# Splitting the attentions of a merged Trainium2 stage into halves by pairs of head groups

## The chip, the cores and the metric

The kernel is one launch on the 8 cores of one Trainium2 chip. The batch of 16 sequences is cut into 8 shares, two sequences (`b` = 0 and 1) on each core, and no core talks to another. The metric is the device time in microseconds of the slowest core. A core has the engines TensorE (PE; its weight loads are listed as PEld), VectorE (DVE), ScalarE (ACT), GpSimd (POOL) and SyncE (SP). Each runs its own list of instructions in order and waits on semaphores.

## The reference, cut to what matters

```python
# x: 16 x 128 tokens x 128 features; ctx: the same shape; g_*: four gates each
x = x + tanh(g_xattn[0]) * L0_xattn(ln(x), ctx, mask, ...)
x = x + tanh(g_ffn[0])   * L0_moe(ln(x), ...)
x = x + tanh(g_xattn[1]) * L1_xattn(ln(x), ctx, ctx, ...)   # 16 heads of 8
x = x + tanh(g_ffn[1])   * L1_moe(ln(x), ...)
# the merged stage ("chain") computes these four lines:
x = x + tanh(g_xattn[2]) * L2_xattn(ln(x), ctx, ...)        # attention 2
x = x + tanh(g_ffn[2])   * fp8_gemm(bf16(ln(x)), ...)       # fp8 rounding, one product
x = x + tanh(g_xattn[3]) * L3_block(ln(x), ctx, ...)
x = x + tanh(g_ffn[3])   * L3_ffn(ln(x), ...)               # 128 -> 512 -> 128, h rounded to fp8

def L3_block(inputs, ctx):
    a = mha(inputs, inputs, inputs, masked=True)             # attention 3, causal
    a = ln(inputs + a)
    c = mha(ctx, ctx, a, masked=False)                       # attention 4
    c = ln(c + c)
    f = relu(c @ Wf + bf)
    return ln(c + f)

def mha(...):     # 16 heads, head dimension 8, 128 queries, 128 keys
    att = softmax(Q K^T / scale); return (att V) Wo + bo, with relu in L3
```

## The kernel before, in words

The change lies in `chain` (line 1927 on) and in the table `HOME` (line 1901). `chain` is the last stage of the program. It has three attentions (`a` = 2, 3, 4), each for both sequences, and the small steps between them. For each engine a list of calls is written out by hand; the lists of the two sequences are interleaved in it. `HOME` says for every step and sequence which of the 8 PSUM banks it uses. `keep_warm` (line 372) issues matmuls of zeros that nobody reads; the stage has 72 of them.

The 16 heads stand as 4 groups `g` of 4 heads `j`. Of every head, the 8 values of a query are split in high and low parts and laid into a strip of 32 rows, so the 4 heads of a group fill the 128 rows. One attention of one sequence goes so:

- `strips` (L2096): PE transposes the 4 groups with `into_strips` (L2064), 4 matmuls of 128x128 in one-pass float32r (listed at L2067); ACT copies 128x512 to `Qs` (L2377). Attention 3 has its own keys: `key_strips` (L2101), copied at L2381.
- `scores(a, b, n)` (L2106): 8 matmuls with K=32 (L2116). `n` picks heads `j` = 2n, 2n+1 of all four groups, and writes two banks. In attention 3 two matmuls 128x512 (`seed`, L2074) lay the causal mask into the banks first.
- `maxima(a, b, n)` on DVE (L2544): one reduction of 128x1024 from PSUM, written negated into the strips.
- `maxima(a, b)` on PE (L2120): when both reductions of the sequence are done, 4 matmuls bring the strips with the maxima back; ACT copies them to `Qn` (L2385), or DVE (`strip_maxima`, L2552) for sequence 1 of attentions 2 and 4.
- `weights(a, b, n)` (L2125): 8 matmuls with K=32 (L2133), seeds first in attention 3; `exps(a, b, n)` on ACT: two exponentials of 128x512 (L2390).
- `sums(a, b, n)` (L2136): 8 float32 matmuls (L2143, two records each), each with 9 columns of weights (8 values and a one); head `j` writes rows 32j to 32j+8, that is, its own group of columns of the array. A call uses two such groups of columns, 2n and 2n+1. ACT copies 128x512 to `OS` after both calls (L2395).
- `turn` (L2148): 4 transpositions; DVE `normalise`: reciprocal (L2561) and product (L2563); `turn_back` (L2155); ACT copies (L2399); `result` (L2159); DVE `finish` (L2570 in attention 2, L2572 on in 3 and 4).

Between attentions 2 and 3 stand the moments (L2501 to L2505), the root on POOL (L1999), `product_normal` (L2520), `rounding` (9 DVE instructions, L1582 to L1598), `rounded`, `product` on PE and ACT, and `product` on DVE (L2593, L2595), which writes X. After attention 4 come `last_normal`, `first`, `first_moments`, `gate_first`, `add_first`, `second_moments`, `second_normal` (L2520), `hidden`, `second`, `store` and the output DMAs.

The order on each engine is what the lists say. On DVE the order in attention 2 ends with `normalise(2, 0)`, `normalise(2, 1)`, `finish(2, 0)`, `product_moments(0)`, `finish(2, 1)`, `product_moments(1)`, `product_normal(0)`, `rounding(0)`, `product_normal(1)`, `rounding(1)`, `product(0)`, `entry(3, 0)`.

## Time and profile before

| what | value |
|---|---|
| time, median of 3 runs | 217.19 us (216.55 to 234.81) |
| the profiled execution's own time | 215.97 us |
| its span, slowest core (core 0) | 214.2 us |
| spans of the 8 cores | 214.2, 212.2, 212.6, 214.1, 212.6, 212.5, 211.3, 212.7 us |
| mean granted TensorE clock of the 8 cores | 0.976, 1.0, 1.0, 0.976, 1.0, 1.0, 1.0, 0.995 |
| busy share of the span: PE, DVE, ACT, POOL | 89%, 57%, 42%, 26% |
| chain that ended last: PE, DVE, POOL, issue, ACT | 70%, 13%, 5%, 5%, 4% |

The span runs from the first to the last instruction of a core; 1.8 us of the profiled execution's own time lie around it. The page shows core 0. The timelines below are of core 1, where they say so, which kept its clock through the merged stage. A row of a timeline merges neighbouring instructions of one form; its second number is their busy time together.

### The profile page before, as it was taken

How to read it: one execution, taken by the hardware profiler on the slowest of the kernel's cores; microseconds unless marked ns; L12 is line 12 of the kernel's file. 1: busy time of each engine (PE TensorE's matmuls, PEld its weight loads, DVE VectorE, ACT ScalarE, POOL GpSimd, SP SyncE). 2: the span in 40 equal slices, each digit the busy share in tenths (PEclk: the TensorE clock that was granted, in tenths of full speed). 3: DMA queues.
4: the chain of work that ended last, by engine and by line, in shares of the span. 5: the costliest groups of instructions: out<-in, count | busy, mean ns of one | idle time of the engine just before them, and what ended most of it. 6: DMA issues, size and time to landing. Idle time of an engine off the chain costs nothing.

```text
span 214.2 us, 4318 instructions; the slowest of 8 cores (211.3 to 214.2 us)
## 1 busy us (share of the span) xinstructions
PE 191.0 (89%) x1637; PEld 143.4 (67%) x1652; DVE 123.1 (57%) x406; ACT 90.8 (42%) x244; POOL 55.3 (26%) x89
## 2 busy tenths in 40 slices
PE   0799979899999999999999999898799998888782
PEld 0577659699999756747978886665356664665342
DVE  1289992578855666365576424713967216824763
ACT  2049994472323433614244223264154563273321
POOL 2200549597895100021020002000242002101330
PEclk9999999999999999999999999658999999999999
DMA  6999999800000059950000000000000000000000
GB/s 119 293 284 326 325 324 342 302 2 3 2 2 3 0 196 392 275 171 0 0 2 3 2 3 0 3 0 0 0 3 0 3 0 0 3 0 3 2 0 25
DMA packets 3908, 18.27 MB, mean 85 GB/s; under 512 B 816, under 2 KB 1200, under 8 KB 3248
## 3 DMA queue, kind: packets, MB, share of 16 engines
q1 hardware_dynamic: 3744, 16.88, 24.7%
q0 software_dynamic: 144, 1.11, 1.6%
q8 instruction: 13, 0.21, 0.4%
q14 instruction: 7, 0.06, 0.1%
HBM read 17.86 MB, written 0.13 MB: 84 GB/s over the span
## 4 chain that ended last, share of the span: by engine, by line
PE 70%; DVE 13%; POOL 5%; issue 5%; ACT 4%; DMA 2%; POOLq 0%; ACTq 0%; DVEq 0%
PE P L376 9%; PE P L2143 6%; PE P L1045 5%; PE P L2067 3%; PE P L1030 3%; PE P L1032 3%; PE P L1031 3%; POOL experts_ew_low L348 3%; PE P L2133 2%; DVE chain_q_strips L2544 2%; PE P L666 2%; PE P L688 2%; PE P L1775 2%; PE P L676 2%; PE P L1797 2%
## 5 line engine op out<-in xcount | busy, mean ns | idle before, releaser
L376 PE MATMUL P<-zeros 128*128 128x512 bf16 x130 | 36.0, 384 | 0.8 <-issue 0.4
L1999 POOL TENSOR_TENSOR rstd<-chain_ve,minus_half 128x1 f32<-128x1 f32 x14 | 7.8, 559 | 60.3 <-DVE chain_ve L2505 60.2
L376 PEld LDWEIGHTS P<-zeros 128*128 128x128 bf16 x142 | 13.6, 103 | 8.5 <-issue 0.3
L2544 DVE TENSOR_REDUCE chain_q_strips<-P 128x8 fp32r<-128x1024 f32 x12 | 14.2, 1222 | 3.9 <-PE P L2116 3.9
L2390 ACT ACTIVATE chain_PrT<-P 128x512 f32<-128x512 f32 x24 | 12.7, 599 | 7.8 <-PE P L2133 7.7
L1086 ACT ACTIVATE experts_gelu<-P 128x256 f32<-128x256 f32 (+1 forms) x24 | 9.0, 382 | 14.9 <-PE P L1032 10.8
L348 POOL TENSOR_TENSOR experts_ew_low<-ew,experts_ew_high 128x704 fp32r<-128x704 f32 x8 | 14.0, 1754 | 0.6
L1030 PE MATMUL P<-experts_x_high,experts_ew_high 128*128 128x256 f32 (+1 forms) x48 | 14.1, 294 | 0.0
L2143 PE MATMUL P<-chain_PrT,V 128*9 128x128 f32 x192 | 13.6, 315 | 0.1
L1032 PE MATMUL P<-experts_x_low,experts_ew_high 128*128 128x256 f32 (+1 forms) x48 | 13.6, 283 | 0.0
L1031 PE MATMUL P<-experts_x_high,experts_ew_low 128*128 128x256 f32 (+1 forms) x48 | 13.6, 282 | 0.0
L1106 DVE TENSOR_TENSOR experts_hidden<-P,experts_gelu 128x256 f32<-128x256 f32 (+1 forms) x24 | 9.8, 421 | 6.4 <-ACT experts_gelu L1086 6.3
L787 ACT ACTIVATE attn_probs<-attn_probs,attn_minus_max 128x128 f32<-128x128 f32 x32 | 12.4, 401 | 0.0
L1045 PE MATMUL P<-ew,experts_hidden 128*128 128x128 f32 (+1 forms) x96 | 11.9, 275 | 0.1
L1045 PEld LDWEIGHTS P<-ew,experts_hidden 128*128 128x128 f32 (+1 forms) x96 | 11.3, 191 | 0.3 <-issue 0.3
L2143 PEld LDWEIGHTS P<-chain_PrT,V 128*9 128x9 f32 x192 | 9.0, 101 | 3.2 <-ACT chain_PrT L2390 0.5
L2561 DVE RECIPROCAL chain_rec<-P 128x16 f32<-128x16 f32 x6 | 1.5, 254 | 16.3 <-PE P L2150 16.3
L2067 PE MATMUL P<-pack_ones,chain_q_strips 128*128 128x128 f32 x48 | 8.7, 306 | 1.4 <-DVE chain_q_strips L2544 1.1
L1030 PEld LDWEIGHTS P<-experts_x_high,experts_ew_high 128*128 128x128 f32 (+1 forms) x48 | 8.7, 180 | 0.3 <-DVE experts_x_low L1096 0.3
L2067 PEld LDWEIGHTS P<-pack_ones,chain_q_strips 128*128 128x128 f32 x48 | 7.0, 206 | 2.9 <-DVE chain_q_strips L2531 0.9
L1031 PEld LDWEIGHTS P<-experts_x_high,experts_ew_low 128*128 128x128 f32 (+1 forms) x48 | 8.6, 180 | 0.0
L1032 PEld LDWEIGHTS P<-experts_x_low,experts_ew_high 128*128 128x128 f32 (+1 forms) x48 | 8.6, 179 | 0.0
(328 smaller groups left out, 443.2 us busy)
## 6 DMA issues: line engine op xcount, KB each, us to landing
ew<-in_ew SPq DMA_DIRECT2D x8, 544.0 KB, 23.4
ew<-in_ew SPq DMA_DIRECT2D x1, 4096.0 KB, 14.9
pack_router<-in_router SPq DMA_DIRECT2D x1, 1360.0 KB, 25.5
router_pack_expert_bias<-in_expert_bias SPq DMA_DIRECT2D x1, 1280.0 KB, 18.0
pack_ones<-in_ones POOLq DMA_DIRECT2D x1, 1088.0 KB, 13.2
pack_attention<-in_attention SPq DMA_DIRECT2D x1, 1024.0 KB, 18.6
pack_rows<-in_rows SPq DMA_DIRECT2D x1, 861.0 KB, 11.6
pack_last<-in_last SPq DMA_DIRECT2D x1, 576.0 KB, 26.5
```

The source lines that it names most:

```text
L348: g.tensor_tensor(c.ew_low[e % RING][:, :], w, high[:, :].bitcast(F32), ALU.subtract).then_inc(c.split_done, 1)
L376: pe.matmul(bank, c.warm[:, 0:128], c.warm[:, :], start=True, stop=True)
L787: last = s.activation(Pr[u % 3][:, n, :], Pr[u % 3][:, n, :], ACT.Exp, bias=nmx[u][:, n:n + 1], accum_out=tot[u][:, n:n + 1])
L1030: pe.matmul(dst, wh, xh[:, :], start=True, stop=False)
L1031: pe.matmul(dst, wl, xh[:, :], start=False, stop=False)
L1032: last = pe.matmul(dst, wh, xl[:, :], start=False, stop=True)
L1045: last = pe.matmul(down_bank(e)[:, toks(b)], Hd[e % 2][0:rows(f), f, toks(b)], w[0:rows(f), e, at:at + 128], start=(f == 0), stop=(f == LAST))
L1106: v.tensor_tensor(Hd[e % 2][0:rows(f), f, :], up_bank(n)[0:rows(f), NTOK:2 * NTOK], G[n % 2][0:rows(f), :], ALU.mult)\
L2067: last = pe.matmul(dst[:, toks(g)], tile[:, g, :, :, :].rearrange("p j r d -> p (j r d)"), c.identr[:, :], start=True, stop=True)
L2143: last = pe.matmul(bank("sums", a, b)[32 * j:32 * j + DK + 1, toks(g)], c.V[a - 1][:, b, 4 * g + j, :], PrT[b][j][:, g, :], start=True, st ...
L2390: s.activation(PrT[b][2 * n + k][:, :, :].rearrange("p g q -> p (g q)"), pair(f"weights{n}", a, b)[:, k, :], ACT.Exp)\
L2544: last = v.tensor_reduce(where, c.P[:, low:high + 1, :].rearrange("p j (g k) -> p j g k", g=4), AX.X, ALU.max, negate=True)
```

## The change

Every attention of the merged stage is cut the other way. A half `n` is now the pair of groups `g` = 2n, 2n+1 with all four heads, where it was two heads of all four groups.

- `strips`, `key_strips`, `maxima` and `turn` on PE issue 2 matmuls for each half, where one call issued 4; their copies on ACT are two of 128x256, where there was one of 128x512.
- PE's `maxima(a, b, n)` waits for one reduction, where it waited for both. The DVE reductions keep their number and shape.
- `scores` and `weights` have 8 matmuls for each half as before, in two calls of 4 (`scores` and `scores_rest`): heads 0 and 1 first, heads 2 and 3 after PE has waited on its own semaphore `half_way` for the end of the first 4. Other calls may stand between.
- `sums(a, b, n)` has 8 matmuls as before; they now go over all four groups of columns in turn.
- ACT copies the first half of the sums (128x256), DVE the second; `normalise` is two pairs of instructions of half the width. DVE's `strip_maxima` is called no more.
- Banks (`HOME`) and all orders are new; `keep_warm` matmuls in the stage are 71 instead of 72. On DVE, `product(0)` and `entry(3, 0)` stand ahead of `rounding(1)`, and `rounding(0)` ahead of `finish(2, 1)`. In the last steps `normal(1)` and `first(1)` come earlier on PE, and `hidden(1, 0)` comes ahead of `hidden(1, 1)`. The three semaphores of the moments become one.

The diff, cut to its core:

```diff
@@ pe
-        def into_strips(dst, tile):
-            for g in range(4):
+        def into_strips(dst, tile, n):
+            for g in (2 * n, 2 * n + 1):
                 last = pe.matmul(dst[:, toks(g)], tile[:, g, :, :, :].rearrange("p j r d -> p (j r d)"), c.identr[:, :],
                                  start=True, stop=True)
...
-        def strips(a, b):
+        def strips(a, b, n):
             pe.wait_ge(q_low[b], a - 1)
             pe.wait_ge(zeroed[b], a - 1)
-            into_strips(bank("strips", a, b), T[b]).then_inc(z_full[b], 1)
...
         def scores(a, b, n):
-            pe.wait_ge(qs_done[b], a - 1)
+            pe.wait_ge(qs_done[n][b], a - 1)
             if a == 3:
-                pe.wait_ge(ks_done[b], 1)
+                pe.wait_ge(ks_done[n][b], 1)
+                seed(pair(f"scores{n}", a, b), 0)
+            some_scores(a, b, n, 0).then_inc(half_way, 1)
+            begun.append(("scores", a, b, n))
+        def scores_rest(a, b, n):
+            pe.wait_ge(half_way, begun.index(("scores", a, b, n)) + 1)
+            some_scores(a, b, n, 2).then_inc(s_full[n][b], 1)
+        def some_scores(a, b, n, first):
             banks, Ks = pair(f"scores{n}", a, b), c.Ks[a - 1]
+            for k in range(2):
+                for j in (first, first + 1):
+                    g, rows = 2 * n + k, strip(j)
+                    last = pe.matmul(banks[:, j % 2, toks(2 * k + j // 2)], Qs[b][rows, g, :], Ks[rows, g, toks(b)],
+                                     start=a != 3, stop=True, skip_group_check=a == 3)
+            return last
+        def maxima(a, b, n):
+            pe.wait_ge(max_done[n][b], a - 1)
+            into_strips(bank(f"maxima{n}", a, b), T[b], n).then_inc(nm_full[b], 1)
+        def weights(a, b, n):
+            pe.wait_ge(qn_done[n][b], a - 1)
             if a == 3:
-                seed(banks, 0)
-            for g in range(4):
-                for k in range(2):
-                    rows = strip(2 * n + k)
-                    last = pe.matmul(banks[:, k, toks(g)], Qs[b][rows, g, :], Ks[rows, g, toks(b)],
+                seed(pair(f"weights{n}", a, b), 1)
+            some_weights(a, b, n, 0).then_inc(half_way, 1)
+            begun.append(("weights", a, b, n))
+        def weights_rest(a, b, n):
+            pe.wait_ge(half_way, begun.index(("weights", a, b, n)) + 1)
+            some_weights(a, b, n, 2).then_inc(w_full[n][b], 1)
+        def some_weights(a, b, n, first):
+            banks, Ks = pair(f"weights{n}", a, b), c.Ks[a - 1]
+            for k in range(2):
+                for j in (first, first + 1):
+                    g, rows = 2 * n + k, strip(j)
+                    last = pe.matmul(banks[:, j % 2, toks(2 * k + j // 2)], Ks[rows, g, toks(b)], Qn[b][rows, g, :],
                                      start=a != 3, stop=True, skip_group_check=a == 3)
-            last.then_inc(s_full[n][b], 1)
-        def maxima(a, b):
-            for n in range(2):
-                pe.wait_ge(max_done[n][b], a - 1)
-            into_strips(bank("maxima", a, b), T[b]).then_inc(nm_full[b], 1)
-        def weights(a, b, n):
-            pe.wait_ge(qn_done[b], a - 1)
-            banks, Ks = pair(f"weights{n}", a, b), c.Ks[a - 1]
-            if a == 3:
-                seed(banks, 1)
-            for g in range(4):
-                for k in range(2):
-                    rows = strip(2 * n + k)
-                    last = pe.matmul(banks[:, k, toks(g)], Ks[rows, g, toks(b)], Qn[b][rows, g, :],
-                                     start=a != 3, stop=True, skip_group_check=a == 3)
-            last.then_inc(w_full[n][b], 1)
+            return last
         def sums(a, b, n):
-            pe.wait_ge(exp_done[n][b], 2 * (a - 1))
+            pe.wait_ge(exp_done[b], 4 * (a - 2) + 2 * n + 2)
             if a == 3:
                 pe.wait_ge(v_done[b], 1)
-            for g in range(4):
-                for j in (2 * n, 2 * n + 1):
-                    last = pe.matmul(bank("sums", a, b)[32 * j:32 * j + DK + 1, toks(g)], c.V[a - 1][:, b, 4 * g + j, :],
-                                     PrT[b][j][:, g, :], start=True, stop=True)
+            for k in range(2):
+                g = 2 * n + k
+                for j in range(4):
+                    last = pe.matmul(bank(f"sums{n}", a, b)[32 * j:32 * j + DK + 1, toks(g)], c.V[a - 1][:, b, 4 * g + j, :],
+                                     PrT[b][2 * n + j % 2][:, 2 * k + j // 2, :], start=True, stop=True)
             last.then_inc(o_full[b], 1)
-        def turn(a, b):
-            pe.wait_ge(o_taken[b], a - 1)
-            for g in range(4):
-                last = pe.transpose(bank("turn", a, b)[:, toks(g)], OS[b][:, toks(g)], c.ident)
+        def turn(a, b, n):
+            pe.wait_ge(o_taken[n][b], a - 1)
+            for g in (2 * n, 2 * n + 1):
+                last = pe.transpose(bank(f"turn{n}", a, b)[:, toks(g)], OS[b][:, toks(g)], c.ident)
             last.then_inc(t_full[b], 1)
         def turn_back(a, b):
-            pe.wait_ge(on_done[b], a - 1)
+            pe.wait_ge(on_done[b], 2 * (a - 1))
             pe.transpose(bank("result", a, b)[:, 0:128], ON[b][:, :], c.ident).then_inc(ont_full[b], 1)
         def result(a, b):
@@ pe, the order of attention 2
-        strips(2, 0)
-        keep_warm(c, pe, 3, idle)
+        strips(2, 0, 0)
+        keep_warm(c, pe, 1, idle)
+        strips(2, 0, 1)
+        keep_warm(c, pe, 1, idle)
+        scores(2, 0, 0)
+        strips(2, 1, 0)
+        scores_rest(2, 0, 0)
         scores(2, 0, 1)
-        strips(2, 1)
-        scores(2, 0, 0)
-        keep_warm(c, pe, 1, idle)
-        scores(2, 1, 1)
-        pe.wait_ge(max_done[1][0], 1)
         scores(2, 1, 0)
-        maxima(2, 0)
+        scores_rest(2, 0, 1)
+        scores_rest(2, 1, 0)
+        strips(2, 1, 1)
+        maxima(2, 0, 0)
         keep_warm(c, pe, 3, idle)
         weights(2, 0, 0)
+        maxima(2, 0, 1)
+        weights_rest(2, 0, 0)
+        keep_warm(c, pe, 1, idle)
+        pe.wait_ge(qn_done[1][0], 1)
+        scores(2, 1, 1)
+        pe.wait_ge(max_done[0][1], 1)
+        weights(2, 0, 1)
+        scores_rest(2, 1, 1)
+        maxima(2, 1, 0)
+        weights_rest(2, 0, 1)
+        sums(2, 0, 0)
         pe.wait_ge(max_done[1][1], 1)
-        weights(2, 0, 1)
-        maxima(2, 1)
-        sums(2, 0, 0)
         weights(2, 1, 0)
-        pe.wait_ge(exp_done[1][0], 2)
+        maxima(2, 1, 1)
+        weights_rest(2, 1, 0)
+        pe.wait_ge(o_taken[0][0], 1)
+        sums(2, 0, 1)
+        pe.wait_ge(qn_done[1][1], 1)
+        turn(2, 0, 0)
         weights(2, 1, 1)
-        sums(2, 0, 1)
+        turn(2, 0, 1)
+        weights_rest(2, 1, 1)
+        turn_back(2, 0)
         sums(2, 1, 0)
+        result(2, 0)
         sums(2, 1, 1)
-        turn(2, 0)
-        turn(2, 1)
-        turn_back(2, 0)
-        result(2, 0)
+        pe.wait_ge(out_taken[0], 1)
+        turn(2, 1, 0)
+        keep_warm(c, pe, 1, idle)
+        turn(2, 1, 1)
+        keep_warm(c, pe, 2, idle)
         turn_back(2, 1)
+        keep_warm(c, pe, 1, idle)
+        st.passed(pe)
         result(2, 1)
-        keep_warm(c, pe, 12, idle)
-        st.passed(pe)
+        keep_warm(c, pe, 2, idle)
         rounded(0)
...
@@ pe, the order of attention 3 from the last reduction on
+        scores_rest(3, 1, 1)
+        maxima(3, 0, 1)
+        weights_rest(3, 0, 0)
+        maxima(3, 1, 0)
+        keep_warm(c, pe, 1, idle)
         weights(3, 0, 1)
-        maxima(3, 1)
+        pe.wait_ge(qn_done[0][1], 2)
+        maxima(3, 1, 1)
+        weights_rest(3, 0, 1)
+        weights(3, 1, 0)
+        pe.wait_ge(qn_done[1][1], 2)
         sums(3, 0, 0)
+        weights_rest(3, 1, 0)
+        weights(3, 1, 1)
+        turn(3, 0, 0)
+        weights_rest(3, 1, 1)
         sums(3, 0, 1)
-        weights(3, 1, 0)
-        weights(3, 1, 1)
-        turn(3, 0)
+        pe.wait_ge(on_done[0], 3)
         sums(3, 1, 0)
+        turn(3, 0, 1)
+        sums(3, 1, 1)
+        turn(3, 1, 0)
         turn_back(3, 0)
-        sums(3, 1, 1)
+        turn(3, 1, 1)
         result(3, 0)
...
@@ act
-        def strips(a, b):
-            act.wait_ge(z_full[b], a - 1)
-            s.copy(Qs[b][:, :, :].rearrange("p g q -> p (g q)"), bank("strips", a, b)).then_inc(qs_done[b], 1)
...
+        def sums(a, b, n):
+            act.wait_ge(o_full[b], 2 * (a - 2) + n + 1)
+            s.copy(OS[b][:, half(n)], bank(f"sums{n}", a, b)[:, half(n)]).then_inc(o_taken[n][b], 1)
@@ dve
+        def sums(a, b, n):
+            dve.wait_ge(o_full[b], 2 * (a - 2) + n + 1)
+            v.tensor_copy(OS[b][:, half(n)], bank(f"sums{n}", a, b)[:, half(n)]).then_inc(o_taken[n][b], 1)
+        def normalise(a, b, n):
+            heads = slice(8 * n, 8 * n + 8)
+            dve.wait_ge(t_full[b], 2 * (a - 2) + n + 1)
+            got = bank(f"turn{n}", a, b).rearrange("p (h s) -> p h s", s=32)[:, heads, :]
+            v.reciprocal(rec[b][:, heads], got[:, :, DK]).then_inc(rec_done[b], 1)
+            dve.wait_ge(rec_done[b], 2 * (a - 2) + n + 1)
+            v.tensor_tensor(ON[b][:, :].rearrange("p (h d) -> p h d", d=DK)[:, heads, :], got[:, :, 0:DK],
+                            rec[b][:, heads].unsqueeze(2).to_broadcast([128, 8, DK]), ALU.mult).then_inc(on_done[b], 1)
         def finish(a, b):
             dve.wait_ge(out_full[b], a - 1)
@@ dve, the order from attention 2 to attention 3
         lows(2, 1)
+        maxima(2, 0, 0)
         maxima(2, 0, 1)
-        maxima(2, 0, 0)
+        maxima(2, 1, 0)
         maxima(2, 1, 1)
-        maxima(2, 1, 0)
-        strip_maxima(2, 1)
-        normalise(2, 0)
-        normalise(2, 1)
+        sums(2, 0, 1)
+        normalise(2, 0, 0)
+        normalise(2, 0, 1)
         finish(2, 0)
         product_moments(0)
+        sums(2, 1, 1)
+        st.passed(dve)
+        normalise(2, 1, 0)
+        product_normal(0)
+        normalise(2, 1, 1)
+        rounding(0)
         finish(2, 1)
         product_moments(1)
-        st.passed(dve)
-        product_normal(0)
-        rounding(0)
+        product(0)
         product_normal(1)
+        entry(3, 0)
         rounding(1)
-        product(0)
-        entry(3, 0)
-        product(1)
         key_lows(0)
         lows(3, 0)
+        product(1)
         entry(3, 1)
+        maxima(3, 0, 0)
         lows(3, 1)
...
```

## Rows read from the trace of the kernel before

**Rows 1.** Timeline, core 1, attention 2: start us, busy us, engine, line, out<-in.
```profile
134.29 4.67 DVE L2544 TENSOR_REDUCE chain_q_strips<-P 128x8 fp32r<-128x1024 f32 x4 [1.73 <-PE P L2116]
...
139.93 1.05 PE L2143 MATMUL P<-chain_PrT,V 128*9 128x128 f32 x16 [0.25 <-ACT chain_PrT L2390]
...
140.91 0.69 PE L2133 MATMUL P<-chain_Qn,Ks 32*128 32x128 f32 x16
...
144.83 0.58 ACT L2395 COPY chain_OS<-P 128x512 f32<-128x512 f32 x1 [0.67 <-PE P L2143]
...
146.04 0.33 PE L2155 MATMUL P<-pack_first,chain_ON 128*128 128x128 f32 x1
...
147.25 0.35 DVE L2570 SCALAR_TENSOR_TENSOR pack_first<-P,pack_rows,pack_first 128x128 f32<-128x128 f32 x1 [0.51 <-PE P L2159]
```

**Rows 2.** Timeline, core 1, between attentions 2 and 3: ends of the fp8 steps.
```profile
151.24 0.29 DVE L1598 TENSOR_TENSOR chain_xq<-chain_work 128x128 bf16<-128x128 f32 x1
...
153.88 0.35 DVE L2595 SCALAR_TENSOR_TENSOR pack_first<-chain_yb,pack_rows,pack_first 128x128 f32<-128x128 bf16 x1
```

**Rows 3.** Timeline, core 1, attention 3.
```profile
159.72 1.23 DVE L2544 TENSOR_REDUCE chain_q_strips<-P 128x8 fp32r<-128x1024 f32 x1 [0.17 <-PE P L2116]
...
164.12 0.66 PE L2116 MATMUL P<-Ks,chain_Qs 32*128 32x128 f32 x8
...
164.82 1.23 DVE L2544 TENSOR_REDUCE chain_q_strips<-P 128x8 fp32r<-128x1024 f32 x1 [0.67 <-PE P L2116]
...
165.84 0.60 PE L2074 MATMUL P<-later,identb 128*128 128x512 bf16 x2
...
166.38 0.66 PE L2133 MATMUL P<-chain_Qn,Ks 32*128 32x128 f32 x8
...
166.97 0.66 PE L2067 MATMUL P<-pack_ones,chain_q_strips 128*128 128x128 f32 x4
...
167.56 1.70 PE L2143 MATMUL P<-chain_PrT,V 128*9 128x128 f32 x32
...
174.79 0.29 DVE L2572 TENSOR_TENSOR chain_t_out<-P,pack_rows 128x128 f32<-128x128 f32 x1 [2.05 <-PE P L2159]
...
177.89 0.29 DVE L2572 TENSOR_TENSOR chain_t_out<-P,pack_rows 128x128 f32<-128x128 f32 x1 [0.72 <-PE P L2159]
```

**Rows 4.** Timeline, core 1, attention 4 and last steps.
```profile
181.03 3.49 DVE L2544 TENSOR_REDUCE chain_q_strips<-P 128x8 fp32r<-128x1024 f32 x3
...
185.03 1.23 DVE L2544 TENSOR_REDUCE chain_q_strips<-P 128x8 fp32r<-128x1024 f32 x1 [0.52 <-PE P L2116]
...
193.83 0.29 DVE L2572 TENSOR_TENSOR chain_t_out<-P,pack_rows 128x128 f32<-128x128 f32 x1 [2.05 <-PE P L2159]
...
196.87 0.29 DVE L2572 TENSOR_TENSOR chain_t_out<-P,pack_rows 128x128 f32<-128x128 f32 x1 [0.42 <-PE P L2159]
...
205.46 0.34 DVE L2520 TENSOR_SCALAR xn<-pack_first,chain_mv,rstd 128x128 f32<-128x128 f32 x1 [0.66 <-POOL rstd L1999]
```

**Rows 5.** Timeline, core 0, attention 2.
```profile
133.24 4.67 DVE L2544 TENSOR_REDUCE chain_q_strips<-P 128x8 fp32r<-128x1024 f32 x4 [1.73 <-PE P L2116]
...
140.15 1.88 PE L2143 MATMUL P<-chain_PrT,V 128*9 128x128 f32 x16
...
143.03 3.70 PE L2143 MATMUL P<-chain_PrT,V 128*9 128x128 f32 x48
...
149.21 0.35 DVE L2570 SCALAR_TENSOR_TENSOR pack_first<-P,pack_rows,pack_first 128x128 f32<-128x128 f32 x1 [0.51 <-PE P L2159]
```

**Rows 6.** Windows, core 0: busy us (x count) of each engine, then PEclk.
```profile
138.00:142.00 4.00, 3.89 (x40) 2.75 (x40) 0.69 (x1) 2.07 (x4) 0.00 (x0) 0.50 0.02 4
```

**Rows 7.** Timeline, core 0, the attention two stages earlier, same matmul shapes.
```profile
88.24 2.37 PE L1298 MATMUL P<-attn_PrT,V 128*9 128x128 f32 x48
...
90.66 0.37 ACT L1457 COPY attn_OS<-P 128x256 f32<-128x256 f32 x1 [1.15 <-PE P L1298]
90.66 0.43 DVE L1538 COPY attn_OS<-P 128x256 f32<-128x256 f32 x1 [0.56 <-PE P L1298]
```

426 lines of the change are left out of this document (248 added, 178 removed).

## The prediction

> **What bounds the kernel now.** The page's chain of work that ended last is read first: 70% of it is PE, 13% DVE, so PE's list sets the pace and the other engines bind where PE waits for them. The cores come next. Core 0 is the slowest with 214.2 us, but it lost its clock once; core 1 kept it and is the clean one to walk along. Then the timeline of the merged stage, for the points from which the stages can be measured. On core 1 the reductions of attention 2 begin at 134.29 and run back to back for 4.67 us, to 138.96; the first `finish` stands at 147.25 [rows 1]. X of sequence 0 is written from 153.88 to 154.23 [rows 2]. In attention 3 the first reduction starts at 159.72 and the last ends at 166.05; the two `finish` start at 174.79 and 177.89 [rows 3]. In attention 4 these are 181.03, 186.26, 193.83 and 196.87, and the last normalisation starts at 205.46 [rows 4]. The reader is to see two things. The four reductions take 5 to 6.5 us of each attention, and from the end of the last one to the first `finish` there pass another 8.3, 8.7 and 7.6 us, in which DVE has little to do and PE goes through weights, sums and turns with ACT between. The change works on that second stretch.
>
> Core 0 shows what the clock costs: from its first reduction to its first `finish` in attention 2 it needs 149.21 - 133.24 = 15.97 us, core 1 12.96 us; the 3.0 us between them go with a granted clock of 0.50, that is 1.2 GHz, in 138 to 142 us [rows 1, 5, 6].
>
> **The prices.** A full call of 8 `sums` matmuls alone takes 140.91 - 139.93 = 0.98 us to the next call at 2.4 GHz [rows 1]. It uses two of the four groups of columns. Does it go faster over four? Two rows say yes. At 1.2 GHz one call alone is busy for 1.88 us and three neighbouring calls (48 records) for 3.70 [rows 5]; three times 1.88 would be 5.6, so two calls on different columns ran beside each other. At 2.4 GHz the same three calls in the attention two stages earlier are busy for 2.37 us [rows 7]; the third waits for its exponentials there and takes its own 0.98 to 1.05, which leaves 1.3 for the first two, 0.65 each. I take 0.63 for a new call; the ends are 0.49 (half of the call now, all four groups full) and 0.98 (no gain). The same is seen on rows of the array: 16 `weights` matmuls over all four strips are busy 0.69 us [rows 1], 8 over two strips 0.66 [rows 3].
>
> A call of 8 scores or weights takes 0.59 to the next call, a call of 4 into the strips 0.59, the two seeds 0.54 [rows 3]. Half a score call I take at 0.30 (ends 0.30 and 0.59), half a strip or turn call at 0.37 (ends 0.30 and 0.59; a little over half, as the change of the kind of matmul is in it). A reduction starts 0.70 after its 8 scores start [rows 3]; with 4 of them 0.41, and I take the same 0.41 for PE's wait on its own `half_way`. No row has such a wait: between 0, where other work lies between (most places), and 0.70. A copy of 128x256 takes 0.37 on ACT and 0.43 on DVE [rows 7], against 0.58 for 128x512 on ACT [rows 1]: two halves cost 0.16 more in sum, hidden where ACT waits for PE, and the first half is out 0.2 earlier. `normalise` in halves costs DVE 0.4 more a sequence, beside PE's next call.
>
> From weights over strips of rows to whole-array strips and on to sums over groups of columns PE goes at 166.38, 166.97 and 167.56 [rows 3]: two changes of the kind of matmul, and each call still takes no more than 0.59. The change has nearly twice as many such turns. The Trainium skill speaks against them: TensorEngine Tiling (Array Packing), Key Properties, says that going from one tiling mode to another empties the array. By the row the turn is in my 0.37; by that rule at its worst the time would be that of rival 2 below.
>
> **Attention 2.** The order puts `scores(2,1,1)` behind the copy of the second half of the maxima (`qn_done[1][0]`), so the fourth reduction starts after a gap on DVE: by my walk the reductions end 0.8 later, at 139.8. After that PE has weights 0.30, maxima half 0.37, weights rest 0.30, sums 0.63, turn 0.37, weights 0.30, turn 0.37, rest 0.30: 2.94. `turn_back(2,0)` waits until the second half is normalised, some 0.4 more; from `turn_back` to `finish` it is 147.25 - 146.04 = 1.21 [rows 1]. Sum 4.55, where 8.3 passed: all four sums of both sequences stood ahead of the first turn, now the last one stands behind `result(2,0)`. `finish(2,0)` at 144.35: -2.9.
>
> **Between 2 and 3.** From `finish` to the end of the first rounding there are 151.53 - 147.25 = 4.3 us, and from there to X 2.7 [rows 1, 2], in which sequence 1's rounding stands ahead of `product(0)`. It now stands behind, which gives only 0.4, as PE and ACT need most of that time for the product anyway; DVE also has one sums copy (0.43) and two normalisations more in the way, already in the walk. But the second rounding is then ahead of `key_lows(0)` and `lows(3,0)`, and from X to the first reduction 6.3 us pass instead of 159.72 - 154.23 = 5.5: +0.8. Sequence 1's X comes no earlier than now, so here half of the lead of sequence 0 can't be used. Sum +0.4, lead -2.5.
>
> **Attention 3.** The reductions are fed by PE with seeds and half calls, key strips and values between them: 7.5 us from first to last end, now 6.3: +1.2. After the last: maxima 0.37, rest 0.30, seeds and half 0.84, sums 0.63, rest 0.30, seeds and half 0.84, turn 0.37, rest 0.30, sums 0.63, sums 0.63, turn 0.37, sums 0.63, turn 0.37, which is 6.6, and 1.2 to `finish(3,0)`: 7.8 for 8.7, -0.9. Sequence 1 gains more: its turn no longer waits for a copy of all four groups after its sums, and its `finish` follows 1.3 behind instead of 3.1. The next attention begins with both, and I count by the second: -1.5 from the end of attention 2's account to `finish(3,1)`, lead -4.0. From there to the first reduction of attention 4 pass 4.2 us instead of 3.14, since DVE has the moments and queries of both sequences to do and PE four `keep_warm` ahead of the strips: +1.1, lead -2.9.
>
> **Attention 4 and the end.** Reductions 5.4 for 5.2, +0.2. After the last: a wait of 0.25, weights 0.30, maxima 0.37, rest 0.30, sums 0.63, weights 0.30, 0.11 of the wait on its own, rest 0.30, sums 0.63, turn 0.37, sums 0.63, turn 0.37, sums 0.63, turn 0.37 and 1.2: 6.7 for 7.6, -0.9. The last steps are a chain over DVE, POOL, PE and ACT of both sequences; `finish(4,1)` follows 1.3 instead of 3.0 behind [rows 4], and with `first(1)` earlier the 11.6 us to the last normalisation become 11.0: -0.6. The steps after that stay. The semaphores made one, and the POOL order (`gate_rows` moved up, 1.2 us in an idle stretch), cost nothing: POOL is at 26%. No DMA moves but the two stores at the end.
>
> **The sum.** -2.9 + 0.4 - 1.5 + 1.1 + 0.2 - 0.9 - 0.6 = -4.2 us. Against the profiled execution: 215.97 - 4.2 = 211.8. The median shown is 1.2 above that execution; the forecast stands against the median, 217.19 - 4.2 = 213.0. That is 1.9%, and 2% (4.3 us, 212.85) is about what a measurement of this kernel can tell from no change. That core 0 lost its clock and core 1 didn't, I leave as it is: the slowest core after is one that loses it once too. The forecast's own range is 211.5 to 214.5.
>
> **Rivals.** (1) *The sums aren't faster over four groups of columns.* Ten of the twelve calls lie on the path (2 in attention 2, 4 and 4): +3.5, so 216.5. For it: no row has one call over four groups. Against: the 3.70 us of [rows 5]. (2) *Every half call keeps the price of a whole one.* Twelve half calls of strips or turns on the path, 0.22 each, +2.6: 215.6. For it: the 0.59 contains a change of mode now [rows 3] and it isn't known how much. Against: 0.59 for 4 leaves room for little but the matmuls. (3) *The other side: PE's clock falls in more attentions.* PE's list has more waits (24 on its own semaphore alone). The place is attentions 3 and 4 of the slowest core; the price is the 3.0 us of core 0 against core 1 for each stretch at 1.2 GHz [rows 1, 5]. One more such stretch leaves -1.2, two more make +1.8: 219.0. It decides from the second. For it: two of eight cores fell in attention 2 though the order is the same on all. Against: fewer microseconds with PE waiting for the sums of both sequences. (4) *Better than forecast*: sums at 0.49 on ten calls, -1.4 more: 211.6, and less if no core loses its clock. That the change doesn't do what it says is no rival: the orders are written out, and the halves are in the code.
>
> **How the numbers follow.** Forecast 0.50, rival 1 0.13, rival 2 0.17, rival 3 0.08, rival 4 0.12. Faster by over 2% are rival 4 and a little under half of the forecast: 0.35. Slower by over 2% (over 221.5) is half of rival 3 and mishaps that no row shows: 0.05. Within 2%: 0.60. The range, 210.2 to 217.6, takes in rivals 1, 2 and 4 and leaves out rival 3 and the ends.
>
> **What would show it.** In the profile after: a `sums` call in about 0.6 us to the next call (0.98: rival 1); 4 strips matmuls in two calls with other work between, 0.37 each (0.59: rival 2); the first `finish` of attention 2 about 10.1 us after the first reduction on a core with full clock, now 13.0; the first reduction of attention 3 12.9 us after that `finish`, now 12.5; the two `finish` of attentions 3 and 4 1.3 us apart, now 3; the last normalisation 67.0 us after the first reduction, now 71.2. The granted clock of each core in the three attentions decides rival 3. The forecast is wrong if the walk to the last normalisation is not 3 us shorter on a core with full clock.

## Result and the profile after

The changed kernel takes 222.75 us (median of 4 runs, 222.58 to 222.9) and the kernel before 216.87 (median of 4): a ratio of 1.0295, 95% interval 1.0256 to 1.0334. It is slower; 213.0 us were forecast. In some executions the cores of one die show a lower clock for long and the time is some per cent longer (234.81 us in one of the kernel before): the medians here are over all executions, the ratios leave such ones out.

The view by core comes first: span and mean granted TensorE clock of each core of the changed kernel.

```profile
core 0: 217.2 us, clock 0.945
...
core 3: 218.7 us, clock 0.945
core 4: 215.9 us, clock 0.965
core 5: 221.0 us, clock 0.927
core 6: 215.8 us, clock 0.965
```

Before, six cores had full clock from attention 2 to the last normalisation and two lost it once. Now no core has it throughout. The timeline gives the stretches; R is the first reduction of an attention, F0 and F1 its two `finish`, SN the last normalisation.

| stretch | before, full clock | after, full clock | forecast | measured | after, clock lost |
|---|---|---|---|---|---|
| R2 to F0 | 12.96 | 10.73 (cores 4, 6) | -2.9 | -2.2 | 12.75 to 15.05 (six cores) |
| F0 to R3 | 12.47 | 12.59 | +0.4 | +0.1 | 12.7 to 13.0 |
| R3 to F1 | 18.17 | 17.30 | -1.5 | -0.9 | none |
| F1 to R4 | 3.14 | 3.97 | +1.1 | +0.8 | none |
| R4 to F0 | 12.80 | on no core | -0.7 | | 18.6 to 20.1 (eight cores) |
| F0 to SN | 11.63 | 10.70 | -0.6 | -0.9 | none |

Each of the five stretches that a core ran at full clock comes within 0.7 us of its forecast: -3.1 us in sum, where their forecasts add up to -3.5. Timeline of core 4, attention 2 (full clock), beside [rows 1]:

```profile
135.18 3.49 DVE L2665 TENSOR_REDUCE chain_q_strips<-P 128x8 fp32r<-128x1024 f32 x3 [1.91 <-PE P L2135]
139.90 1.23 DVE L2665 TENSOR_REDUCE chain_q_strips<-P 128x8 fp32r<-128x1024 f32 x1 [1.23 <-PE P L2135]
...
142.28 0.62 PE L2170 MATMUL P<-chain_PrT,V 128*9 128x128 f32 x16
142.84 0.44 PE L2177 MATMUL P<-pack_first,chain_OS 128*128 128x128 f32 x2
143.20 0.44 PE L2159 MATMUL P<-chain_Qn,Ks 32*128 32x128 f32 x4
...
144.57 0.33 PE L2182 MATMUL P<-pack_first,chain_ON 128*128 128x128 f32 x1 [0.20 <-DVE chain_ON L2690]
...
145.91 0.35 DVE L2697 SCALAR_TENSOR_TENSOR pack_first<-P,pack_rows,pack_first 128x128 f32<-128x128 f32 x1 [1.39 <-PE P L2186]
```

A `sums` call takes 142.84 - 142.28 = 0.56 to the next call, where it took 0.98; a half turn 0.36. From the end of the last reduction to `finish` there pass 145.91 - 141.13 = 4.8 us for 8.3 (walk: 4.55). The reductions take 5.95 for 4.67 (walk: 5.5), since DVE idles 1.23 us ahead of the fourth. In attention 3 of core 4, against [rows 3], the two `finish` are 1.35 apart (in attention 4 they are 1.20 to 1.35 apart); the last row is its last normalisation:

```profile
174.45 0.28 DVE L2699 TENSOR_TENSOR chain_t_out<-P,pack_rows 128x128 f32<-128x128 f32 x1
...
175.80 0.29 DVE L2699 TENSOR_TENSOR chain_t_out<-P,pack_rows 128x128 f32<-128x128 f32 x1
...
209.09 0.34 DVE L2641 TENSOR_SCALAR xn<-pack_first,chain_mv,rstd 128x128 f32<-128x128 f32 x1 [0.66 <-POOL rstd L2010]
```

Attention 4 is where the time is lost. Timeline of core 5, the slowest, beside [rows 4]:

```profile
183.49 1.23 DVE L2665 TENSOR_REDUCE chain_q_strips<-P 128x8 fp32r<-128x1024 f32 x1
...
183.70 0.44 PE L2135 MATMUL P<-Ks,chain_Qs 32*128 32x128 f32 x4
...
187.38 1.23 DVE L2665 TENSOR_REDUCE chain_q_strips<-P 128x8 fp32r<-128x1024 f32 x1 [1.23 <-PE P L2135]
...
187.75 0.69 PE L2159 MATMUL P<-chain_Qn,Ks 32*128 32x128 f32 x4
...
190.15 1.23 DVE L2665 TENSOR_REDUCE chain_q_strips<-P 128x8 fp32r<-128x1024 f32 x1 [1.55 <-PE P L2135]
...
197.59 1.04 PE L2170 MATMUL P<-chain_PrT,V 128*9 128x128 f32 x16
...
203.53 0.29 DVE L2699 TENSOR_TENSOR chain_t_out<-P,pack_rows 128x128 f32<-128x128 f32 x1
```

Half calls go from 0.44 to 0.69 us and the sums from 0.62 to 1.04 behind 185.5. The windows of the same core say what changed there (width; busy time of PE, its weight loads, DVE, ACT and POOL; then the granted clock, DMA share and GB/s):

```profile
183.50:185.50 2.00, 2.00 (x16) 1.36 (x15) 1.80 (x2) 0.59 (x2) 0.00 (x0) 1.00 0.00 0
185.50:202.50 17.00, 16.94 (x132) 10.62 (x133) 4.84 (x10) 6.64 (x15) 0.00 (x0) 0.50 0.01 2
```

PE is busy for 2.00 of 2.00 us when the clock falls to 0.50 (1.2 GHz), and for 16.94 of the 17 us that it stays there. On all cores of the changed kernel PE was busy for 1.75 to 2.00 of the 2.00 us ahead of each fall in attentions 2 and 4. In the kernel before it was 1.61 ahead of core 0's fall in attention 2. So in the changed kernel the clock falls with little or no waiting of PE, which rival 3 had held to be the cause.

From R2 to the last output core 5 needs 84.15 us, core 0 of the kernel before 78.30: 5.85 us more, about the difference of the medians (5.88). The two profiled executions differ by 6.9, as core 5 also comes to its R2 1.0 us later than core 0 did (R2 stands at 133.2 to 134.7 us on the cores before and at 133.4 to 135.2 after). The 5.85 are -0.9 in attention 2 (both lost their clock there), +0.4 from there to R3, -0.9 in attention 3, +0.8 from there to R4, **+7.2 in attention 4**, and -0.9 at the end.

### The profile page after: what moved, and what is told of

Read it like the earlier page. It is cut to its first block, busy times and chain, and to the rows that moved or that the text cites. A ratio compares the mean times of both kernels' runs of the same rounds, so it can differ in the third digit from the quotient of the medians.

```text
span 221.0 us, 4370 instructions; the slowest of 8 cores (215.8 to 221.0 us)
## 1 busy us (share of the span) xinstructions
PE 203.9 (92%) x1651; PEld 147.4 (67%) x1651; DVE 125.2 (57%) x422; ACT 93.1 (42%) x260; POOL 55.6 (25%) x89
## 4 chain that ended last, share of the span: by engine, by line
PE 76%; DVE 11%; POOL 5%; issue 3%; DMA 2%; ACT 1%; POOLq 0%; DVEq 0%; ACTq 0%
PE P L376 10%; PE P L2159 6%; PE P L1045 5%; PE P L2078 5%; PE P L2170 4%; PE P L2135 3%; PE P L1030 3%; PE P L1032 3%; PE P L1031 3%; POOL experts_ew_low L348 2%; PE P L2177 2%; PE P L666 2%; PE P L676 2%; PE P L688 2%; PE P L1775 2%
## 5 line engine op out<-in xcount | busy, mean ns | idle before, releaser
L376 PE MATMUL P<-zeros 128*128 128x512 bf16 x141 | 41.7, 390 | 0.0
L2483 ACT ACTIVATE chain_PrT<-P 128x512 f32<-128x512 f32 x24 | 13.3, 598 | 5.1 <-PE P L2159 5.1
L2159 PEld LDWEIGHTS P<-chain_Qn,Ks 32*128 32x128 f32 x96 | 10.0, 256 | 6.8 <-issue 5.3
L2159 PE MATMUL P<-chain_Qn,Ks 32*128 32x128 f32 x96 | 13.9, 379 | 0.1
L1045 PE MATMUL P<-ew,experts_hidden 128*128 128x128 f32 (+1 forms) x96 | 11.9, 275 | 0.1
L2078 PE MATMUL P<-pack_ones,chain_q_strips 128*128 128x128 f32 x48 | 11.5, 334 | 0.1
L2170 PE MATMUL P<-chain_PrT,V 128*9 128x128 f32 x192 | 10.7, 364 | 0.0
L2135 PE MATMUL P<-Ks,chain_Qs 32*128 32x128 f32 x96 | 9.9, 330 | 0.1
L2078 PEld LDWEIGHTS P<-pack_ones,chain_q_strips 128*128 128x128 f32 x48 | 8.4, 219 | 2.4 <-ACT LT L2441 0.5
L2135 PEld LDWEIGHTS P<-Ks,chain_Qs 32*128 32x128 f32 x96 | 7.0, 213 | 4.2 <-issue 2.5
L2479 ACT CAST chain_Qn<-P 128x256 fp32r<-128x256 f32 x12 | 4.5, 373 | 12.1 <-PE P L2078 12.1
## 6 DMA issues: line engine op xcount, KB each, us to landing
ew<-in_ew SPq DMA_DIRECT2D x1, 4096.0 KB, 15.2
```

The costliest lines, as they stand in the source:

```text
L376: pe.matmul(bank, c.warm[:, 0:128], c.warm[:, :], start=True, stop=True)
L1045: last = pe.matmul(down_bank(e)[:, toks(b)], Hd[e % 2][0:rows(f), f, toks(b)], w[0:rows(f), e, at:at + 128], start=(f == 0), stop=(f == LAST))
L2078: last = pe.matmul(dst[:, toks(g)], tile[:, g, :, :, :].rearrange("p j r d -> p (j r d)"), c.identr[:, :], start=True, stop=True)
L2135: last = pe.matmul(banks[:, j % 2, toks(2 * k + j // 2)], Qs[b][rows, g, :], Ks[rows, g, toks(b)], start=a != 3, stop=True, skip_group_che ...
L2159: last = pe.matmul(banks[:, j % 2, toks(2 * k + j // 2)], Ks[rows, g, toks(b)], Qn[b][rows, g, :], start=a != 3, stop=True, skip_group_che ...
L2170: last = pe.matmul(bank(f"sums{n}", a, b)[32 * j:32 * j + DK + 1, toks(g)], c.V[a - 1][:, b, 4 * g + j, :], PrT[b][2 * n + j % 2][:, 2 * k ...
```

## The experiments

All twelve are run beside the kernel before, at 215.9 to 216.75 us. The times with a star are of one execution each, and have no interval. "Fell" counts the cores of the profiled execution whose clock fell within R2 to F0 and within R4 to F0. A zero is one `keep_warm` matmul, some 0.21 us.

| kernel | median us | fell in 2, in 4 | R4 to F0, us |
|---|---|---|---|
| before | 216.9 | 2, 0 | 12.80 |
| changed | 222.75 | 6, 8 | 18.6 to 20.1 |
| e1 changed, 8 zeros in attention 4 | 225.45 | 7, 7 | 15.30 kept, 22.2 to 22.5 |
| e2 the same in 2 and 4 | 228.02 | 3, 7 | 15.30 kept, 21.0 to 23.6 |
| e3 before, no zeros in 4 | 221.92* | 4, 8 | 17.3 to 18.8 |
| e4 changed, sums by head | 223.07* | 8, 8 | 19.9 to 20.2 |
| e5 changed, 21 zeros in 4 | 224.81* | 7, 0 | 17.67 |
| e6 changed, 8 zeros early in 4 | 221.19* | 7, 6 | 14.33 kept, 15.8 to 18.3 |
| e7 before, new last steps | 217.82 | 3, 0 | 12.80 |
| e8 changed, calls of 4 not woven | 226.24 | 7, 8 | 20.0 to 22.4 |
| e9 before, 4 zeros in 2 | 215.64 | 0, 0 | 12.80 |
| e10 changed, 7 zeros in 2, 11 in 4 | 223.72 | 2, 1 | 15.09 kept |
| e11 as e5, zeros over 32 rows | 228.94* | 7, 8 | 20.7 to 23.7 |
| e12 before, zeros of 4 over 32 rows | 223.13* | 1, 8 | 19.6 to 19.8 |

**e1 and e2: zeros in the changed kernel.** One `keep_warm(c, pe, 1, idle)` ahead of each `scores_rest` and `weights_rest` of attention 4 (e1), of 2 and 4 (e2):

```
+        keep_warm(c, pe, 1, idle)
         scores_rest(4, 0, 0)
```

> The changed kernel with one more keep_warm matmul ahead of each of the 8 scores_rest and weights_rest calls of attention 4 (8 more matmuls of zeros, about 0.21 us each at full clock). Theory C (the time is lost because TensorE's clock falls to 1.2 GHz in attention 4): the granted clock from the first reduction of attention 4 to its first finish goes from 0.59-0.66 to near 1.00 on most cores, and these 18.6 to 20.1 us become 13 to 14.5; total 216 to 218 us. Theory W (the order in halves has longer waits in attention 4 whatever the clock): the stretch stays above 17 us, and the total is no lower than 222.

> The same in attentions 2 and 4 (16 more matmuls of zeros). Theory C: no core falls to 1.2 GHz in either, attention 2 from its first reduction to its first finish takes 11 to 12.5 us on all cores (10.7 on the two cores of the changed kernel that kept the clock, 12.8 to 15.1 on the six others), attention 4 takes 13 to 14.5, total 213 to 216 us, under the kernel before. Theory W: attention 2 gets 1 to 2 us longer on the cores that kept the clock, attention 4 stays above 17, total 222 to 225.

e1 is 1.0429 of before (1.0328 to 1.0530), e2 1.0555 (1.0495 to 1.0614): their medians lie above the change's, though e1's interval still touches the change's 1.0256 to 1.0334. Theory C's forecast for both was wrong, as eight zeros didn't hold the clock of attention 4 on seven cores. But one program gave both cases side by side: core 3 of e1 and core 7 of e2 kept the clock and needed 15.30 us (13 to 14.5 had been expected at full clock), where the others needed 22.2 to 22.5 in e1 and 21.0 to 23.6 in e2. The clock alone is worth some 7 us in this stretch. In attention 2 of e2 it is 12.30 on five cores and 16.5 on three.

**e3: the zeros of the kernel before.** The 11 zeros between `queries(4, 1)` and `turn(4, 1)` are taken out.

```
         queries(4, 1)
-        keep_warm(c, pe, 2, idle)
         scores(4, 0, 1)
```

> The kernel before with the 11 keep_warm matmuls of attention 4 between its first queries and its last turn left out. If the clock depends on the zeros wherever they are missing, and not on the halves as such: the clock falls to 1.2 GHz in attention 4 on most cores, and the 12.80 us from first reduction to first finish become 15 to 17; total 219 to 222. If the whole calls of 8 matmuls keep the clock by themselves: clock 1.00, the stretch stays at 11.5 to 12.8, and the total at 214 to 217.

The old attention 4 loses its clock on all eight cores too, and 12.80 us become 17.3 to 18.8 (15 to 17 expected). Here the missing zeros also leave PE idle: on core 1 it was busy for 0.95 of the 2.00 us ahead of the fall. e12 tells the two apart. The full clock that the forecast took as given hung on 11 matmuls whose output nobody reads.

**e4: order of the sums.** `for j in range(4)` outside, `for k in range(2)` inside.

> The changed kernel with the 8 matmuls of each sums call in the order head by head, so that neighbours use the same group of columns. If the overlap of the four groups of columns is what takes a call from 0.98 to 0.56 us: a call takes 0.8 to 1.0 us again at full clock, and the total rises by 1 to 3 us. If it is the issue alone that sets a call: 0.56 us and no change. Should the shorter calls be what lets the clock fall, cores keep it in attention 2 where they lost it.

R3 to F1 is 17.42 us for 17.30, a call busy for 0.65 us for 0.62. With all four groups of columns in use the order of the eight matmuls is worth 0.03 a call. The 0.8 to 1.0 us of the first theory don't come. The calls stayed short and the clock fell in attention 2 on all eight cores, so the question whether short calls let it fall isn't answered here.

**e5 and e6: how many zeros, and where.** e6 raises four `keep_warm` calls between `scores(4,0,0)` and `weights(4,0,0)` from 1 to 3; e5 has e1's and 13 more up to `sums(4,0,0)`.

> The changed kernel with 21 more keep_warm matmuls of zeros in attention 4: one before each scores_rest and weights_rest (the 8 of the earlier run) and one more at each keep_warm from scores(4,0,0) up to sums(4,0,0), 13 places' worth. From attention 4's first reduction to its first finish, 8 more zeros took 22.2 to 22.5 us on the seven cores whose clock fell, and 15.30 on the one that kept it. Theory N (it is a matter of how much PE is fed): with 13 more, most cores keep full clock, and the stretch takes 15.3 to 18 us on them; the whole 219 to 222. Theory T (feeding zeros between calls does not hold the clock; each zero matmul is only more work): the clock falls on 6 to 8 cores and the stretch takes 23 to 26 us; the whole 227 to 230.

> The changed kernel with two more zeros at each of the four keep_warm(1) that stand between scores(4,0,0) and weights(4,0,0): 8 more, as many as in the earlier run, but all while DVE reduces, which PE waits for there. Theory N (how much PE is fed matters, wherever): as the earlier run, one or no core keeps the clock, 22.2 to 22.5 us from first reduction to first finish, the whole 225. Theory P (it matters that the zeros stand where PE is idle, ahead of the fall, which comes 1.3 to 4 us after the first reduction): four or more cores keep full clock, and the stretch takes 14 to 15.5 us there, the whole 217 to 220 by the cores that keep it.

In e5 all eight cores keep the clock in attention 4, in 17.67 us, so theory T fails. Windows, e5, core 3:

```profile
179.31:196.99 17.68, 17.52 (x167) 9.73 (x165) 7.23 (x15) 7.48 (x17) 0.00 (x0) 1.00 0.01 2
```

The whole is still 224.81, because 18 of the zeros lie in the stretch and attention 2 fell on seven cores (16.6 us on the slowest). In e6 two cores keep the clock all through attention 4, the other six lose it 8 to 10.5 us after R4, later than in the changed kernel (1.3 to 4 us): the early zeros held it, and on six cores it falls some time after they end. Neither theory's count of cores came true, but P's direction did. e6 core 4 shows attention 4 at full clock with six zeros more between R4 and F0:

```profile
181.18 1.23 DVE L2665 TENSOR_REDUCE chain_q_strips<-P 128x8 fp32r<-128x1024 f32 x1 [0.55 <-PE P L2135]
183.03 1.23 DVE L2665 TENSOR_REDUCE chain_q_strips<-P 128x8 fp32r<-128x1024 f32 x1 [0.63 <-PE P L2135]
185.23 1.23 DVE L2665 TENSOR_REDUCE chain_q_strips<-P 128x8 fp32r<-128x1024 f32 x1 [0.97 <-PE P L2135]
187.26 1.23 DVE L2665 TENSOR_REDUCE chain_q_strips<-P 128x8 fp32r<-128x1024 f32 x1 [0.81 <-PE P L2135]
...
195.51 0.28 DVE L2699 TENSOR_TENSOR chain_t_out<-P,pack_rows 128x128 f32<-128x128 f32 x1
```

From the last reduction's end to `finish` 195.51 - 188.49 = 7.0 us pass (7.6 before, forecast 6.7). The reductions take 7.3 us, where 5.2 was measured before and 5.4 forecast; six zeros are at most 1.3 to 1.5 of that. At full clock and without zeros the stretch is an estimate: 17.67 with 18 zeros and 15.30 with 7 give 0.215 each and 13.8 without any; 15.09 with 9 (e10) and 14.33 with 6 give 0.25 each and 12.8. So 12.8 to 13.8, at best level with before, where 12.1 was forecast.

**e7: the last steps alone.** The kernel before with the new orders behind the last `finish`:

```
-        keep_warm(c, pe, 5, idle)
         normal(1)
-        keep_warm(c, pe, 1, idle)
+        keep_warm(c, pe, 2, idle)
         first(1)
         first_back(1)
-        keep_warm(c, pe, 5, idle)
+        keep_warm(c, pe, 9, idle)
```

and the DVE, POOL and bank orders that go with it.

> The kernel before with nothing of the change but the new orders after the last finish (normal(1) and first(1) earlier on PE with their keep_warm calls, last_normal(1) and gain(1) ahead of first(0) on DVE, keep(1) ahead of root(6,0) on POOL, the banks of these steps). Attention's clock should stay as before: nothing ahead of attention 4's end is touched. Theory C (the change's loss lies in the granted clock of attentions 2 and 4): from the first finish of attention 4 to the last normalisation 11.0 to 11.3 us (11.63 before, 10.70 in the changed kernel, where the second finish also comes 1.7 us earlier), the rest as before; median 216.1 to 216.5 beside 216.8, ratio 0.997 to 0.999. Rival: the new end moves the pressure on PE back so that the clock falls in attention 4 too: that stretch over 17 us, median over 220.

Both were wrong: 1.0077 (1.0037 to 1.0117), and attention 4 kept its clock on every core. The clock falls behind it, at 200.3 to 202.3 us on all eight. Windows, e7, core 0:

```profile
197.08:199.08 2.00, 1.03 (x4) 0.45 (x4) 1.20 (x6) 0.51 (x2) 0.63 (x2) 1.00 0.00 0
...
201.00:206.00 5.00, 4.54 (x13) 1.92 (x13) 3.21 (x14) 0.37 (x1) 1.91 (x4) 0.50 0.00 2
```

F0 to SN is 11.9 to 12.2 us for 11.63, and SN to the end 4.5 to 5.9 for 4.13. In the changed kernel the same steps run at full clock. From the second `finish` to SN it takes 9.35 us there and 8.59 before, so the 0.9 that it gains from the first `finish` comes wholly from the second standing 1.35 behind instead of 3.04. Why the same steps keep the clock there and lose it here, the traces suggest. e7 takes away the five zeros ahead of `normal(1)`, but its input comes no earlier, as the second `finish` still stands 3.04 behind: PE idles 0.89 us ahead of `normal(1)` and is busy for 1.03 of 2.00 us (the first row), 3.3 to 1.3 us ahead of core 0's fall. In the kernel before the zeros stand there (1.57 and 1.37 of 2.00 behind the second `finish`), and in the changed kernel `normal(1)` doesn't wait (1.68 and 1.64 in the same steps). No run put zeros back to test it.

**e8: calls of four side by side.** Each `_rest` of attention 4 directly behind its first half:

```
         scores(4, 0, 0)
+        scores_rest(4, 0, 0)
         keep_warm(c, pe, 1, idle)
-        scores_rest(4, 0, 0)
```

> The changed kernel with each scores_rest and weights_rest of attention 4 directly behind its first half, so that no strips, maxima or zeros stand between them; the number of matmuls is the same. PE then waits for the first half to be written before it goes on, which the calls between had covered. Theory S (the split calls woven into each other are what slows attention 4, through the late feeding of DVE's third and fourth reduction): DVE's idle time ahead of these, 1.2 us each, falls under 0.7, and the stretch from first reduction to first finish falls by 1 us or more from 18.6 to 20.1 us, even at the low clock. Theory C (the clock decides, whatever the order): the clock falls on 7 or 8 cores, the stretch stays at 18.5 to 21 us, median 221.5 to 224.5.

1.0466 (1.0384 to 1.0547). On core 5, whose clock fell only at 182.8, the four reductions take 5.9 us:

```profile
178.69 1.23 DVE L2665 TENSOR_REDUCE chain_q_strips<-P 128x8 fp32r<-128x1024 f32 x1
180.09 1.23 DVE L2665 TENSOR_REDUCE chain_q_strips<-P 128x8 fp32r<-128x1024 f32 x1 [0.18 <-PE P L2135]
181.94 1.23 DVE L2665 TENSOR_REDUCE chain_q_strips<-P 128x8 fp32r<-128x1024 f32 x1 [0.63 <-PE P L2135]
183.36 1.23 DVE L2665 TENSOR_REDUCE chain_q_strips<-P 128x8 fp32r<-128x1024 f32 x1 [0.19 <-PE P L2135]
```

DVE's gaps closed as theory S has it, and the stretch still grew, to 20.0 to 22.4 us, at the low clock on every core. The clock decides, though not "whatever the order": this order is 1 to 2 us worse at it, which fits PE's uncovered waits on its own first halves; that wasn't measured by itself.

**e9: the kernel before with its two slow cores mended.**

```
         scores(2, 1, 0)
+        keep_warm(c, pe, 2, idle)
         maxima(2, 0)
```

and one each ahead of `maxima(2, 1)` and `sums(2, 0, 0)`.

> The kernel before with four more keep_warm matmuls of zeros in attention 2, where PE waits there anyway: two ahead of maxima(2,0) (0.39 us of idle time), one ahead of maxima(2,1) and one ahead of sums(2,0,0) (0.25 us of idle time). In the kernel before, two of eight cores lost PE's full clock in attention 2 and took 15.97 us from first reduction to first finish, the others 12.96; these two cores were the slowest of the execution. Theory C (a stretch at half clock costs 3 us in attention 2, and zeros in PE's gaps hold the clock): no core falls in attention 2, 13.0 to 13.3 us on all, and the median of the whole is 214.3 to 215.5 beside 216.2, ratio 0.991 to 0.997. Rival (the fall of those cores comes from what ran ahead of attention 2, so zeros within it change nothing): one to three cores still fall, 16 us there, median 216.2 to 217.0.

No core falls in attention 2 of the profiled execution: 12.96 us on all eight, spans 210.8 to 212.6 us, where the slowest had 214.2. The four zeros lie in PE's idle time and cost nothing:

```profile
core 0: 211.5 us, clock 1.000
...
core 3: 212.4 us, clock 1.000
core 4: 212.6 us, clock 0.996
```

The median over runs is 215.64 beside 216.0, 0.9968 (0.9935 to 1.0001): the smallest of all medians here, but its interval touches 1, so the whole isn't shown to be faster. Single executions, listed by core, still gave spans of 214.4 us at a mean clock of 0.996 and 216.0 at 0.992, so the slowest core isn't set by attention 2's clock in each of them.

**e10: the change at full clock.** Seven zeros in attention 2, eleven in attention 4.

> The changed kernel with 7 more keep_warm matmuls of zeros in attention 2 (one each ahead of scores_rest(2,0,0), scores(2,0,1), scores_rest(2,0,1), maxima(2,0,0), weights_rest(2,0,0), scores_rest(2,1,1), sums(2,0,0)) and 11 in attention 4 (the 8 of the run with zeros ahead of the weights, and one each ahead of weights(4,0,1), weights(4,1,0) and sums(4,0,0)). Theory C (the whole loss of the change is the granted clock): six or more cores keep full clock in both stretches; attention 2 then takes 12.0 to 12.3 us from first reduction to first finish and attention 4 14.5 to 15.2, the other stretches as in the changed kernel; from R2 at 134.5 the last output ends near 211, and the median is 215.0 to 217.5, ratio 0.995 to 1.006: the change brought level with the kernel before, its shorter steps spent on zeros. If the clock still falls in attention 2 on more than two cores (as with 16 zeros spread over both, where three of eight fell), the median is 218 to 220. Rival (halves cost more than they give even at full clock): stretches at full clock longer than these, above 12.5 and 16 us.

On six of eight cores the clock holds through both; there R2 to F0 is 12.43 us, R4 to F0 15.09 and the spans 212.9 to 214.0:

```profile
core 3: 213.4 us, clock 0.997
core 4: 212.9 us, clock 0.996
core 5: 213.2 us, clock 0.996
```

From R2 to the last output such a core needs 76.7 us, one of the kernel before at full clock 75.3. Theory C's forecast for the whole (215.0 to 217.5) failed: six executions took 219.01 to 237.12 us, 223.72 in the median, and no interval can be given. In the shortest, 219.01, one core fell; in the other five several cores did. On the cores that kept the clock C's numbers nearly hold (12.43 where 12.0 to 12.3 was expected, 15.09 within 14.5 to 15.2). But the zeros that keep the clock (1.7 us in attention 2, 0.4 ahead of R4 and some 2 behind it) cost more than the halves save, 2.5 us in all if attention 4 is taken at 13.3.

**e11 and e12: what about the zeros holds the clock.** Same number, place and columns, but 32 rows of the array for 128:

```
-        pe.matmul(bank, c.warm[:, 0:128], c.warm[:, :], start=True, stop=True)
+        pe.matmul(bank[0:128, :], c.warm[0:32, 0:128], c.warm[0:32, :], start=True, stop=True)
```

> The changed kernel with 21 more matmuls of zeros in attention 4 at the places of the run that kept full clock on all eight cores there, but each over 32 rows of the array instead of 128 (same 512 columns, same bank). In the changed kernel PE is busy without a gap (2.00 of 2.00 us) when the clock falls in attention 4. Theory R (what is at work on the array holds the clock, not that PE is busy): the clock falls on six or more cores, 26 to 30 us from first reduction to first finish, the whole over 229. Theory G (the zeros hold it because they fill PE's time, whatever their shape): all cores keep it, 17.4 to 18.0 us (17.66 with the full ones).

> The kernel before with the 11 keep_warm matmuls of attention 4 (from queries(4,1) to turn(4,1)) over 32 rows of the array instead of 128, number and places as they are. Without any of them the clock fell on all eight cores, 17.3 to 18.8 us from first reduction to first finish. Theory R (what is at work on the array holds the clock): it falls again on most cores, 17 to 20 us, the whole 220 to 223. Theory G (PE's time filled is enough): it falls on none, 12.80 us, the whole 216.

With 128 rows the clock fell in attention 4 on none of eight cores in e5 and in the kernel before; with 32 rows it fell on all eight in both. Theory G is ruled out, and R has what it forecast but for the time of e11, 26 to 30, which was too high: 20.7 to 23.7. Two things bound this: e11 and e12 are one execution each, and some of the small zeros of e11 run beside scores on other rows. The 228.94 us of e11 aren't attention 4's alone, as its slowest core fell in attention 3 too and took 21.34 us from R3 to F1, where the others took 17.31. Windows of the kernel before and of e12, core 4, from R4 on:

```profile
181.38:183.38 2.00, 1.76 (x15) 1.18 (x15) 2.00 (x3) 0.59 (x1) 0.00 (x0) 1.00 0.00 0
183.38:185.38 2.00, 2.00 (x20) 1.51 (x18) 1.49 (x2) 0.59 (x1) 0.00 (x0) 1.00 0.04 8
```

```profile
181.33:183.33 2.00, 1.84 (x14) 1.19 (x15) 2.00 (x3) 0.59 (x1) 0.00 (x0) 0.97 0.00 0
183.33:185.33 2.00, 2.00 (x10) 0.89 (x9) 1.58 (x2) 0.00 (x0) 0.00 (x0) 0.50 0.04 8
```

PE is as busy in the one as in the other, and only one keeps its clock: busy time as the profile counts it doesn't tell which will. The scores and weights are themselves matmuls over 32 rows, and the sums give 9 columns; the change packs these closer. That this is how it loses the clock fits e3, e5 and e12, but it is argued, not shown: no run changed the shape of the scores or sums themselves.

## Why the prediction was wrong

- **The step that failed** is the sentence "That core 0 lost its clock and core 1 didn't, I leave as it is." The rows had a core at half clock in 138 to 142 us, in work of this kind [rows 5, 6]; the forecast turned two attentions into denser runs of small matmuls and kept the clock of the old ones. The sentence puts the cost of new falls at nothing and gives no reason. Measured in the profiled execution: the fall goes from two cores to six in attention 2 and from none to eight in attention 4, +7.2 us there on the slowest core.
- **Rival 3** named the result, with 0.08, but three of its parts were off. The cause: not more waits, as PE was busy for 1.75 to 2.00 of the 2.00 us ahead of each fall. The place: attentions 2 and 4, not 3 in the changed kernel's profiled execution. The price: not 3.0 us a stretch but up to 4.3 in attention 2 (15.05 - 10.73) and, by e1 and e2 with their zeros, some 7 in attention 4. The clock also stayed low for longer: 10.2 us on core 0 before, 13.7 in attention 2 and 17.1 in attention 4 on core 5 after. The slowest core loses its clock twice, where once was forecast, and one new fall was enough to decide; the text said that two were needed.
- **Attention 4** at full clock was mis-sized as well: the reductions were to cost +0.2, but PE feeds them late and they take at least 0.6 more than before. By the estimate 12.8 to 13.8 us stand for the 12.1 forecast. With it the walk from R2 to the last normalisation is 68.1 to 69.1 us at full clock, 2.1 to 3.1 less than the 71.2 before: the prediction asked for 4.2, and took less than 3 as its sign of being wrong. So the gain was too high by 1 to 2 us even without the clock. The prediction's own items for this stretch add up to 6.76, not 6.7.
- **Half scores and weights** measure 0.37 where 0.30 was taken; strips and turns 0.36 to 0.37 as taken. Attention 2 falls 0.7 short of its forecast by this and by DVE's gap, attention 3 by 0.6. The rivals' sums counted one call too many each: the walk has nine `sums` calls and eleven half strips or turns, not ten and twelve.
- **Right were** the sums at 0.56 (0.63 taken; rival 1 fell), the two `finish` 1.20 to 1.35 apart, F0 to R3 and F1 to R4 within 0.3, and the end within 0.35. **Rival 2** fell, and with it the page's rule at its worst (the Trainium skill, TensorEngine Tiling (Array Packing), Key Properties: a change of mode empties the array): a half turn with a change on both sides took 0.36 us.

## What to carry to other kernels

Where a stage runs in small matmuls, its granted clock is a part of its cost like any wait: look in the windows by core at who has already fallen, and price a denser order with the clock lost before counting what it saves. Zeros over the whole array, in PE's idle time, are free and may save a core 3 us (e9, where the whole moved by less than its interval); on PE's path each costs its 0.2 us and soon more than a reordering gives (e5, e10). Compare stages on a core at full clock first, to see whether the order or the clock is at fault.
